# Eight-core decoder: other step order, a third PSUM bank for the first head group, and a two-operation split of the maxima in the second cross attention

### What does this kernel compute?

```python
q = (x_normed @ Wq + bq)   # 256 x 128, 16 heads of 8
k = (ctx @ Wk + bk)        # 512 x 128
v = (ctx @ Wv + bv)
scores = q_h @ k_h.T / sqrt(8)          # per head 256 x 512
out_h = softmax(scores) @ v_h
x = x + relu(concat(out_h) @ W1 + b1) @ W2 + b2
```

### Which lines change?

In the first group (g = 0) the turned steps take three PSUM banks in turn (4, 5, 6) where they took two (4, 5). Bank 6 is also where `e_weigh` adds up, so the first `e_weigh` waits for six exponentials. The order on TensorE in group 0 becomes: maxima, scores 5, steps 0, 1, 2, scores 6, steps 3, 4, scores 7, steps 5, 6, scores 8, step 7, first weighing, maxima of group 1, second weighing, scores 9. In the later groups the scores of the next heads stand behind steps 0, 1, 3 and 5 (behind 1, 3, 5 and 7 before). ScalarE copies the queries of group 1 after all eight exponentials of group 0 (after seven before). The split of the maxima is written straight to its place, in two VectorE operations where there were three.

```diff
         def turned_bank(u):
+            if u < 2 * JY:
+                return (4, 5, 6)[u % 3]
             return 4 + u % 2 if u < FREE_FROM else (4, 5, 0, 1, 2, 3)[(u - FREE_FROM) % 6]
...
             def e_weigh(g, mt):
                 pe.wait_ge(S["e_exp"], 2 * JY * g + JY * (mt // 2 + 1))
+                if mt == 0 and g == 0:
+                    pe.wait_ge(S["e_exp"], 2 * JY - 2)
...
-            ahead = JY + 3
             for k in range(JY + 1):
                 e_scores(k)
                 keep_clock(4, 3)
             e_maxima(0)
-            for k in range(JY + 1, ahead):
-                e_scores(k)
-            for g in range(GY):
+            e_scores(JY + 1)
+            for n in range(2 * JY):
+                e_turned(0, n)
+                if n in (2, 4, 6):
+                    e_scores(JY + 1 + n // 2)
+            e_weigh(0, 0)
+            e_maxima(1)
+            e_weigh(0, 1)
+            e_scores(2 * JY + 1)
+            for g in range(1, GY):
+                steps = (0, 1, 3, 5)
                 for n in range(2 * JY):
                     e_turned(g, n)
-                    k = ahead + JY * g + n // 2
-                    if n % 2 == 1 and k < HY:
-                        e_scores(k)
-                    if n == 2 and g >= 1:
+                    if n in steps and JY * (g + 1) + 2 + steps.index(n) < HY:
+                        e_scores(JY * (g + 1) + 2 + steps.index(n))
+                    if n == 2:
                         e_weigh(g - 1, 2)
                         e_weigh(g - 1, 3)
-                    if n == (4 if g else 5) and g + 1 < GY:
+                    if n == 4 and g + 1 < GY:
                         e_maxima(g + 1)
-                    if n == 7 and g >= 1:
+                    if n == 7:
                         e_turn_out(g - 1)
...
-                    if n == (5 if g else 6) and g + 1 < GY - 1:
+                    if n == (5 if g else 7) and g + 1 < GY - 1:
                         e_with_maxima(g + 1)
...
             def e_split_maxima(g):
                 dve.wait_ge(S["e_max"], maxima_done(JY * g + JY - 1))
-                o.did(V.tensor_copy(MEH[g % 2][:, :], ME[g % 2][:, :]))
                 if g >= 2:
                     dve.wait_ge(S["e_t"], g - 1)
-                o.wait()
                 nm = NMX[g % 2][:, :].rearrange("p (m c) -> p m c", c=BY)
-                whole, high = (b.rearrange("p (m o) -> p m o", o=1) for b in (ME[g % 2][:, :], MEH[g % 2][:, :].bitcast(f32)))
-                V.tensor_copy(nm[:, :, MX:MX + 1], high)
-                V.tensor_tensor(nm[:, :, MX + 1:MX + 2], whole, high, ALU.subtract).then_inc(S["e_max"], 1)
+                high, low = nm[:, :, MX:MX + 1], nm[:, :, MX + 1:MX + 2]
+                whole = ME[g % 2][:, :].rearrange("p (m o) -> p m o", o=1)
+                o.did(V.tensor_copy(high, whole))
+                o.wait()
+                V.tensor_tensor(low, whole, high.bitcast(f32), ALU.subtract).then_inc(S["e_max"], 1)
```

More of the change, by code:

```diff
@@ L139, in decoder @@
         ME = [first.sb(f"e_max{i}", NT * JY) for i in range(2)]
-        MEH = [first.sb(f"e_max_high{i}", NT * JY, f32r) for i in range(2)]
         VE = first.sb("e_values", MT * HY * BY)
@@ L1655, in e_split_maxima @@
                 dve.wait_ge(S["e_max"], maxima_done(JY * g + JY - 1))
-                o.did(V.tensor_copy(MEH[g % 2][:, :], ME[g % 2][:, :]))
                 if g >= 2:
                     dve.wait_ge(S["e_t"], g - 1)
+                nm = NMX[g % 2][:, :].rearrange("p (m c) -> p m c", c=BY)
+                high, low = nm[:, :, MX:MX + 1], nm[:, :, MX + 1:MX + 2]
+                whole = ME[g % 2][:, :].rearrange("p (m o) -> p m o", o=1)
+                o.did(V.tensor_copy(high, whole))
                 o.wait()
-                nm = NMX[g % 2][:, :].rearrange("p (m c) -> p m c", c=BY)
-                whole, high = (b.rearrange("p (m o) -> p m o", o=1) for b in (ME[g % 2][:, :], MEH[g % 2][:, :].bitcast(f32)))
-                V.tensor_copy(nm[:, :, MX:MX + 1], high)
-                V.tensor_tensor(nm[:, :, MX + 1:MX + 2], whole, high, ALU.subtract).then_inc(S["e_max"], 1)
+                V.tensor_tensor(low, whole, high.bitcast(f32), ALU.subtract).then_inc(S["e_max"], 1)
             def e_over_sums(g):
```

### What does the profiler show before the change?

The page is one execution under the profiler, slowest core; times in us unless marked ns, Lnnn a source line. Parts: engine busy times, 40 slices in busy tenths (PEclk is TensorE's granted clock), DMA queues, the critical chain, the costliest instruction groups (busy, mean ns, idle before and its releaser), DMA issues.

```text
span 182.3 us, 3353 instructions; the slowest of 8 cores (178.6 to 182.3 us)
## 1 busy us (share of the span) xinstructions
PE 168.1 (92%) x1190; PEld 123.0 (67%) x1195; DVE 108.4 (59%) x306; ACT 103.0 (56%) x249; POOL 77.5 (43%) x145
## 2 busy tenths in 40 slices
PE   7679999999999789998999989899999999999992
PEld 2365776677656446977999756546766656599992
DVE  2606566666833375477975755499897221576675
ACT  2427496666661646456975645745775863383330
POOL 2302737666680428982940111399940000133340
PEclk9978999999999999999999999999999999999999
DMA  5799989400000000000000150000000000000000
GB/s 117 190 406 323 339 275 348 153 23 4 0 0 4 0 0 0 4 0 0 0 4 4 29 216 4 0 0 0 0 4 0 0 4 0 0 0 5 0 0 29
DMA packets 2995, 11.31 MB, mean 62 GB/s; under 512 B 322, under 2 KB 1475, under 8 KB 2212
## 3 DMA queue, kind: packets, MB, share of 16 engines
q1 hardware_dynamic: 2980, 11.11, 18.5%
HBM read 10.98 MB, written 0.13 MB: 61 GB/s over the span
## 4 chain that ended last, share of the span: by engine, by line
PE 66%; DVE 14%; ACT 6%; POOL 5%; DMA 4%; issue 2%; SPq 1%; DVEq 0%
PE PP L235 60%; DVE e_max L1649 4%; DMA a_wqk<-in_wqk 4%; POOL a_probs L404 3%; PE PP L528 2%; DVE a_negmax L1295 2%; PE PP L678 2%; ACT a_probs L1000 2%; PE PP L472 1%; ACT e_probsT L1212 1%; POOL rstd L366 1%; DVE pack_start L1467 1%; DVE a_probsT L1302 1%; ACT a_qk_high L993 1%; POOL b_inv_norms L366 1%
## 5 line engine op out<-in xcount | busy, mean ns | idle before, releaser
L366 POOL TENSOR_TENSOR rstd<-bn_mean_var,minus_half 128x2 f32<-128x2 f32 (+1 forms) x6 | 4.5, 756 | 43.5 <-DVE bn_mean_var L1242 42.7
L235 PE MATMUL PP<-ones_for_clock 128*128 128x512 bf16 x74 | 20.5, 407 | 1.7 <-POOL ones_for_clock L389 1.3
L1212 ACT ACTIVATE e_probsT<-PP 128x512 f32<-128x512 f32 x32 | 17.7, 600 | 6.6 <-PE PP L235 6.0
L1000 ACT ACTIVATE a_probs<-PP,a_negmax 128x256 f32<-128x256 f32 x32 | 14.8, 473 | 8.8 <-DVE a_negmax L1295 8.8
L1649 DVE TENSOR_REDUCE e_max<-PP 128x2 f32<-128x1024 f32 x16 | 18.9, 1220 | 1.4 <-PE PP L235 1.3
L404 POOL TENSOR_SCALAR a_probs<-a_probs,a_recip 128x256 f32<-128x256 f32 x32 | 15.0, 487 | 11.0 <-DVE a_recip L1307 11.0
L1467 DVE SCALAR_TENSOR_TENSOR pack_start<-PP,router,pack_start 128x128 f32<-128x128 f32 x50 | 14.3, 344 | 4.9 <-PE PP L235 4.7
L235 PEld LDWEIGHTS PP<-ones_for_clock 128*128 128x128 bf16 x79 | 7.5, 103 | 10.7 <-issue 4.3
L1295 DVE TENSOR_REDUCE a_negmax<-PP 128x2 f32<-128x512 f32 x16 | 10.3, 683 | 5.8 <-PE PP L235 5.8
L235 PE MATMUL PP<-e_q_with_max,e_k_stacked 128*128 128x256 f32 x64 | 12.8, 305 | 0.0
L457 POOL TENSOR_TENSOR hidden<-silu,up 128x256 f32<-128x256 f32 x9 | 6.7, 740 | 14.3 <-ACT silu L1130 14.3
(11 more groups left out here) (268 smaller groups left out, 446.8 us busy)
## 6 DMA issues: line engine op xcount, KB each, us to landing
c_w<-in_w SPq DMA_DIRECT2D x2, 1024.0 KB, 13.5
pack_fw<-in_fw SPq DMA_DIRECT2D x1, 1104.0 KB, 26.7
f_gate<-in_fg SPq DMA_DIRECT2D x1, 1088.0 KB, 15.6
f_up<-in_fu SPq DMA_DIRECT2D x1, 1088.0 KB, 5.1
pack_cw<-in_cw SPq DMA_DIRECT2D x1, 1028.0 KB, 18.5
pack_ew<-in_ew SPq DMA_DIRECT2D x1, 838.0 KB
a_wqk<-in_wqk SPq DMA_DIRECT2D x1, 768.0 KB
pack_aw<-in_aw SPq DMA_DIRECT2D x1, 768.0 KB, 11.0
```

The costliest lines, as they stand in the source:

```text
L235: return mm_(o, l, r, start=first, stop=last)
L366: nc.gpsimd.tensor_tensor(dst, src, halves[:, 0:src.shape[1]], ALU.pow).then_inc(done, 1)
L1000: last = A(PA[h % 4][:, i * N:(i + 1) * N], pb(h % 3, i * N, (i + 1) * N), ACT.Exp, bias=NMXA[:, 2 * h + i:2 * h + i + 1], accum_out=SUMA[ ...
L1212: A(PTE[k][:, 2 * j * N:(2 * j + 2) * N], pb(turned_bank(u)), ACT.Exp, scale=1.0 / math.sqrt(EY)).then_inc(S["e_exp"], 1)
```

### How fast was the old version?

| | before |
|---|---|
| time, median of 3 runs (lowest to highest) | 184.56 us (183.37 to 184.82) |
| profiled execution: its own time | 184.28 us |
| profiled execution: span of core 0, the slowest | 182.3 us, granted TensorE clock 0.989 |
| spans of the other cores | 178.6 to 180.3 us, clock 1.000 |
| TensorE busy | 168.1 us (92%) |
| VectorE busy | 108.4 us (59%) |
| ScalarE busy | 103.0 us (56%) |
| all 32 exponentials of stage e, ScalarE | 17.7 us, 600 ns each |
| all 16 maxima of stage e, VectorE | 18.9 us, 1220 ns each |
| 125.30 to 140.00 us: TensorE busy | 14.64 of 14.70 us |

### What did the forecast say?

TensorE was taken to bound the stretch once turned steps run, after VectorE's maxima. A lead of 0.8 us at group 1, 0.4 at group 2's maxima, 0.9 at the last gave 184.56 - 0.9 = 183.7 us, range 182.7 to 184.7.

### Faster or slower?

The kernel now needs 1.0% less time.

The kernel after took 182.5 us (median of 4 runs, 182.25 to 182.82) beside 184.69 us before (4 runs, 183.37 to 184.87): a ratio of 0.9898, 95% interval 0.9848 to 0.9947. The ratios are those recorded with their intervals; they are not quotients of the medians, which would give 0.988 and 0.999. Executions in which a whole group of cores was slowed (one of the kernel before at 203.23 us, one of the kernel with the shorter split alone at 186.07 us) are left out of the medians and ratios.

What follows compares the result with a forecast made beforehand.

Steps and rivals of the forecast that it cites:

- The first group: Group 0 of stage e: first exponential some 0.6 us earlier by order, 0.2 by split; group 1 begins 0.8 us earlier.
- The order's part: Group 0 on TensorE: with the turned steps ahead of the scores, the first exponential starts some 0.6 us earlier.
- The split's part: Before group 0's maxima: the split loses its first operation, 0.27 us, and the first exponential starts about 0.2 us earlier.
- Only about 0.4 us of the lead is left at group 2's maxima: Group 1: scores stand later, head 11's maximum is hardly earlier, so the 0.8 us lead shrinks to about 0.4 us.
- The forecast's strongest way to a slower kernel: Group 1: late scores of heads 9 and 10 idle VectorE about a microsecond; 185.3 us with the lead lost; no separate chance.
- The lead there is back to 0.9 us: Last group's maxima: group 0's turning out no longer behind a head's scores, plus the shorter split, restore the lead to 0.9 us.
- Everything behind moved along unchanged: After the last group's maxima: what follows keeps its length and moves along with the 0.9 us lead.

### Why was the prediction right in direction, and wrong in two terms?

The prediction was 183.7 us, a gain of 0.9 us or half a per cent. Measured were 182.5 us in the first series, 0.2 us under the range's end of 182.7, with a ratio of 0.9898, just past the 1% to which the forecast gave a chance of 0.09. A longer series gave medians of 182.61 us after and 182.82 us before and a ratio of 0.9969 (0.9931 to 1.0007), within 1% as forecast. The direction is shown inside the stage; in the whole time that interval leaves it open. That the forecast lies between the two measured gains is luck: neither the excess of the one nor the shortfall of the other is in its sum.

**The main cause of the measured outcome.** Of the 2.2 us between the medians of the first series (the span of the slowest core fell as much), 0.4 us are the change. That is what it shortens stage e by, counted from the start of its first maximum to the start of its last exponential (30.7 to 30.8 us before, 30.3 to 30.4 us after). The rest lies ahead of stage e, in the slowest core's start. In the profiled execution of before, core 0's TensorE waited 2.16 us for a weight block, its clock fell to 0.50, and it began stage e at 117.68 us beside 115.96 us on the slowest core after. When the kernel before was run again 59 times, executions whose slowest core had a mean clock of 0.988 to 0.990 took 184.26 to 184.98 us and all others 182.33 to 183.51 us; 11 were of that kind. The kernel after had such a core in 1 of its 14 timed executions, at 184.13 us, and in none of the four of the first series. That before had it in three of its four runs there is inferred from their times (184.56 us and more). The change itself is not the cause, as far as the longer series tells: 0.2 us between the medians. Why three of four came so is open: at 11 in 59, an estimate gives three or more of four about 2% of the time. The forecast took one baseline of three runs as given and asked nothing of it.

**The first group: right.** It forecast the first exponential 0.8 us earlier, and group 1 as well: 0.74 and 0.92 us. The order's part was 0.64 us, as forecast (0.6). The split's part was 0.10 us and not 0.2: the subtraction, 0.16 us alone, took 0.30 us while GpSimd was at work. The forecast had ScalarE at 0.60 us an exponential; where none had to wait they began 0.48 us apart, eight of them within 4.03 us. That the third bank is needed for this holds: with the new order on two banks they took 4.88 us, and stage e 31.2 to 31.3 us, 0.9 us more.

**"Only about 0.4 us of the lead is left at group 2's maxima": wrong, nothing is left.** The step named head 11's maximum but not the wait ahead of it, at head 9. Head 9's scores stand behind group 1's maxima and both weighings, VectorE idles 0.74 us for them, and the three maxima that follow (3.49 us in one piece) set when group 2's maxima can be split: 0.14 us later than before, which the shorter split just makes good. Before and after, this split follows the last of these maxima at once, so VectorE's chain sets its start, and the lead of TensorE's queue never reached it. Moving that one call ahead of the maxima shortened the stage from 30.4 to 29.8 us. The forecast's strongest way to a slower kernel, VectorE idling a microsecond for the scores of heads 9 and 10 and 185.3 us in all, named this wait and mispriced it. The 0.74 us stand in place of 0.65 us that VectorE idled one head later in the kernel before, so they ate the lead and no more.

**"The lead there is back to 0.9 us" (at the last group's maxima): mis-sized, 0.44 us.** The mechanism was there: the turning out of group 0 no longer stands behind a head's scores and comes 0.57 us earlier, and the last split starts 0.3 us earlier (23.36 to 23.07 us from the first maximum) and is itself 0.13 us shorter. The forecast had this step add 0.5 us to the 0.4 us left; it added 0.44 us to nothing. So about the whole error was brought along from the step before. Everything behind moved along unchanged (0.43 us at the last exponential), as forecast.

**What the forecast did not see.** The gain depends on how VectorE's split of the maxima meets the operations with which GpSimd splits weights at the same time. The shorter split alone, in the old order, made the stage 0.3 us shorter; order and third bank with the old split made it 0.4 us longer than before; both together made it 0.4 us shorter. The order by itself moves the second group's split onto a GpSimd operation, beside which a copy of 0.17 us took 0.72 us. With the shorter split the last VectorE operation begins at most 0.02 us before the GpSimd one and is not held up; no wait in the kernel sees to that.

### What carries over to other kernels?

When steps are moved ahead in one engine's queue, list what each moved or passed call was feeding: a gain of 0.9 us in the first group was worth nothing two groups later, since the call pushed back fed the engine whose chain of maxima came next, and one line put it right. Try the parts of a change alone and together before a part is judged. For the slowest of eight cores, look at each core's start and clock before a difference of 1% is believed. Counted from an event inside the stage, all cores of a run agreed within 0.1 us (two cores of one run apart, which GpSimd held up), where whole times scattered by 1 to 2 us.

### What did the runs show of the hardware?

Small VectorE operations wait for a GpSimd operation that began before them. In the first profiled execution of the kernel before, core 4 (the second split) lost what most other cores did not:

```profile
123.95 0.40 POOL L382 CAST f_up_high<-f_up 128x256 fp32r<-128x256 f32 x1
123.96 0.42 DVE L1656 CAST e_max_high<-e_max 128x8 fp32r<-128x8 f32 x1
124.42 0.18 DVE L1662 CAST e_negmax<-e_max_high 128x8 fp32r<-128x8 f32 x1
124.44 0.74 POOL L384 TENSOR_TENSOR f_up_low<-f_up,f_up_high 128x256 fp32r<-128x256 f32 x1
124.50 0.71 DVE L1663 TENSOR_TENSOR e_negmax<-e_max,e_max_high 128x8 fp32r<-128x8 f32 x1
```

On core 1 the copy began first, by 0.01 us:

```profile
124.06 0.17 DVE L1656 CAST e_max_high<-e_max 128x8 fp32r<-128x8 f32 x1
124.07 0.42 POOL L382 CAST f_up_high<-f_up 128x256 fp32r<-128x256 f32 x1
```

A copy and a subtraction of eight columns that began 0.01 and 0.06 us behind a GpSimd operation last about as long as it, 0.42 and 0.71 us; on core 1 they take 0.17 and 0.16 us. Cores 4 and 6 of that execution took 31.3 us for the stage, the others 30.7 to 30.8. The maxima, which read PSUM, stay at 1.21 to 1.23 us with GpSimd at work beside them. The Trainium skill, page "SBUF — State Buffer", section "SBUF: two separate sides", says that VectorE and GpSimd share a pair of ports under an exclusive lock, which the one that starts first holds for its whole instruction; on VectorE's side this is for operations in a two-port mode, or with two SBUF inputs against a GpSimd operation that reads SBUF. The rows agree: a VectorE operation that started second ends 0.03 to 0.04 us behind the GpSimd one, and one that started first is not held up. So it is with all 608 operations of these splits in the eight profiled executions: the 230 that began with no GpSimd operation under way took 0.18 us at most, and none of the 378 that began during one ended before it. In which mode the copies ran no trace shows.

Exponentials of 128x512 that have their input ready overlap on ScalarE: in the kernel after the first group's eight last 0.59 to 0.67 us each, and begin 0.47 to 0.49 us apart.

A core whose TensorE waited 2.16 us for one weight block near the start ran at clock 0.50 to 0.69 from 11 to 15 us, and began stage e 1.72 us behind the slowest core of the other trace. Executions whose slowest core had a mean clock of 0.988 to 0.990, as that core had, ended 1.5 to 2.2 us above the median of the others (182.80 us). That was 11 of 59 executions of the kernel before; that each of them had such a wait is not shown.
